# Layer 0's feed-forward: up product scaled by ScalarE, norm weight and Newton steps on GpSimd, down product one turn later

### What is the reference?

```python
EPS = 1e-05
RMS_EPS = 1e-06

def activation_quant(x, num_bits=8):
    qn = -2 ** (num_bits - 1)
    qp = 2 ** (num_bits - 1) - 1
    xf = x.astype(jnp.float32)
    s = qp / jnp.clip(jnp.max(jnp.abs(xf), axis=-1, keepdims=True), EPS, None)
    return (jnp.clip(jnp.round(xf * s), qn, qp) / s).astype(x.dtype)

def weight_quant(w):
    wf = w.astype(jnp.float32)
    s = 1.0 / jnp.clip(jnp.mean(jnp.abs(wf)), EPS, None)
    return (jnp.clip(jnp.round(wf * s), -1.0, 1.0) / s).astype(w.dtype)
...
def rms_norm(x, weight, eps=RMS_EPS):
    xf = x.astype(jnp.float32)
    var = jnp.mean(xf * xf, axis=-1, keepdims=True)
    return weight * (xf * jax.lax.rsqrt(var + eps)).astype(x.dtype)
h = jax.nn.silu(bit_linear(x, w_gate)) * bit_linear(x, w_up)
h = rms_norm(h, ln_weight)
return bit_linear(h, w_down)
```

### What was edited?

The last raw weight pass is clamped before the rounding, and the weight sums are ScalarE's. In the turns ScalarE keeps the scaled up product in SBUF, and the root is exp(-0.5 ln(v)); GpSimd makes h times norm weight (without the root, which the quantizing scale takes in), the Newton steps and the units. Quantize of h is one turn behind the product, its down product another turn; the input of a batch is made two turns ahead. The first six and last four turns are unrolled, the rest is a loop over pairs.

```diff
--- before.py
+++ after.py
@@ -1933,6 +1933,23 @@
     return dve.tensor_scalar(q, tile, ROUND, None, ALU.subtract)
 
 
+class TernaryHalves(Ternary):
+
+
+    def sum_scalar(self, act):
+
+        act.activation(self.q[:, :, :], self.raw[:, :, :], ACT.Abs, accum_out=self.total[:, :]).then_inc(self.summed, 1)
+
+    def vector(self, dve, step, out, guard, eps):
+
+        dve.wait_ge(self.spread, 1)
+        step(dve.tensor_scalar(self.unit[:, :], out, 1.0 / self.count, eps, ALU.mult, guard))
+        step(dve.reciprocal(self.scale[:, :], self.unit[:, :]))
+        step(dve.tensor_scalar(self.raw[:, :, :], self.raw[:, :, :], self.scale[:, :], 1.0, ALU.mult, ALU.min))
+        step(dve.tensor_scalar(self.raw[:, :, :], self.raw[:, :, :], -1.0, ROUND, ALU.max, ALU.add))
+        step(dve.tensor_scalar(self.q[:, :, :], self.raw[:, :, :], ROUND, None, ALU.subtract))
+
+
 def L0_ffn(kit):
 
     nc, bank = kit.nc, kit.bank
@@ -1942,36 +1959,55 @@
     with ExitStack() as ctx:
         ph = Phase(kit, ctx, "L0f")
         pre_norm, leaving, weights = Norm(ph), Leaving(ph), kit.weights["L0f"]
-        wg, wu, wd = Ternary(ph, "wg", C, F, weights), Ternary(ph, "wu", C, F, weights), Ternary(ph, "wd", FC, D, weights)
+        wg, wu, wd = TernaryHalves(ph, "wg", C, F, weights), TernaryHalves(ph, "wu", C, F, weights), TernaryHalves(ph, "wd", FC, D, weights)
         lnw = weights.lnw
         q, qT = ph.sb("q", [128, D], BF16), ph.sb("qT", [128, C, 128], BF16)
-        peak, scale, peak_h = ph.sb("peak", [128, 1]), ph.sb("scale", [128, 1]), ph.sb("peak_h", [128, 1])
-        unit = ph.sb("unit", [128, 2])
-        gate, h, square = ph.sb("gate", [128, F]), ph.sb("h", [128, F]), ph.sb("square", [128, F])
-        sig = ph.sb("sig", [128, F])
-        ssum, rms, rms_eps = ph.sb("ssum", [128, 1]), ph.sb("rms", [128, 1]), ph.sb("rms_eps", [128, 1])
+        peak, scale = ph.sb("peak", [128, 1]), ph.sb("scale", [128, 1])
+        unit, unit_g = ph.sb("unit", [128, 2]), ph.sb("unit_g", [128, 2])
+        gate, up, sig, h = (ph.sb(n, [128, F]) for n in ("gate", "up", "sig", "h"))
+        hl = ph.sb("hl", [128, 2, F])
+        ssum, rms, newton = ph.sb("ssum", [128, 2]), ph.sb("rms", [128, 2]), ph.sb("newton", [128, 1])
+        rms_eps, level, inv_levels = (ph.sb(n, [128, 1]) for n in ("rms_eps", "level", "inv_levels"))
+        peak_h, scale_h, unit_h = ph.sb("peak_h", [128, 1]), ph.sb("scale_h", [128, 1]), ph.sb("unit_h", [128, 2])
         hq, hqT = ph.sb("hq", [128, F], BF16), ph.sb("hqT", [128, FC, 128], BF16)
         dve_own, weights_ready, eps_made = ph.sem("dve_own"), ph.sem("weights_ready"), ph.sem("eps_made")
         q_ready, q_turned, qT_ready = ph.batch_sem("q_ready"), ph.batch_sem("q_turned"), ph.batch_sem("qT_ready")
         gate_made, up_made, unit_ready = ph.batch_sem("gate_made"), ph.batch_sem("up_made"), ph.batch_sem("unit_ready")
-        gate_exp, gate_log = ph.batch_sem("gate_exp"), ph.batch_sem("gate_log")
-        gate_ready, h_ready, rms_ready = ph.batch_sem("gate_ready"), ph.batch_sem("h_ready"), ph.batch_sem("rms_ready")
+        gate_exp, gate_log, up_kept = ph.batch_sem("gate_exp", 2), ph.batch_sem("gate_log"), ph.batch_sem("up_kept", 2)
+        product_made = ph.batch_sem("product_made", 2)
+        sig_ready, h_ready, hl_ready = ph.batch_sem("sig_ready"), ph.batch_sem("h_ready"), ph.batch_sem("hl_ready")
+        squared, rms_log, rms_ready, refined = (ph.batch_sem(n) for n in ("squared", "rms_log", "rms_ready", "refined"))
+        peak_ready, left, pool_own = ph.batch_sem("peak_ready"), ph.batch_sem("left"), ph.sem("pool_own")
         hq_ready, hq_turned, hqT_ready, y_made = ph.batch_sem("hq_ready"), ph.batch_sem("hq_turned"), ph.batch_sem("hqT_ready"), ph.batch_sem("y_made")
-        squared, banks_read = ph.batch_sem("squared"), ph.batch_sem("banks_read")
+        FIRST, LAST = -2, B + 2
+
+        def turns(eng, turn):
+
+            for t in range(FIRST, 4):
+                turn(t, t % 2, t)
+            with eng.Fori(0, (B - 6) // 2) as i:
+                for odd in range(2):
+                    turn(i * 2 + (4 + odd), odd, 4 + odd)
+            for t in range(B - 2, LAST):
+                turn(t, t % 2, t)
+
+        live = lambda t: 0 <= t < B
         block = ctx.enter_context(nc.Block())
+
         @block.tensor
         def _(pe):
             for i, w in enumerate((wg, wu, wd)):
                 w.tensor(kit, pe, bank[i][:, 0:1])
             pe.wait_ge(weights_ready, 1)
 
-            def front(b, first=False):
-
+            def turn_q(b):
                 pe.wait_ge(q_ready.sem, q_ready.after(b))
                 turn_bf16(kit, pe, bank[0][:, 0:128].bitcast(BF16), q, C).then_inc(q_turned.sem, 1)
+
+            def rise(b, first):
                 pe.wait_ge(qT_ready.sem, qT_ready.after(b))
                 if not first:
-                    pe.wait_ge(banks_read.sem, banks_read.after(b - 1))
+                    pe.wait_ge(product_made.sem, product_made.after(b - 1))
                 for w, banks, made in ((wg, bank[1:3], gate_made), (wu, bank[3:5], up_made)):
                     for i in range(2):
                         for k in range(C):
@@ -1979,121 +2015,211 @@
                                              start=(k == 0), stop=(k == C - 1))
                     last.then_inc(made.sem, 1)
 
-            def back(b):
+            def turn_h(b):
                 pe.wait_ge(hq_ready.sem, hq_ready.after(b))
                 turn_bf16(kit, pe, bank[5][:, :].bitcast(BF16), hq, FC).then_inc(hq_turned.sem, 1)
+
+            def fall(b, first):
                 pe.wait_ge(hqT_ready.sem, hqT_ready.after(b))
+                if not first:
+                    pe.wait_ge(left.sem, left.after(b - 1))
                 for k in range(FC):
                     last = pe.matmul(bank[6][:, 0:D], hqT[:, k, :], wd.q[:, k, :], start=(k == 0), stop=(k == FC - 1))
                 last.then_inc(y_made.sem, 1)
 
-            front(0, first=True)
-            with pe.Fori(0, B - 1) as b:
-                front(b + 1)
-                back(b)
-            back(B - 1)
+            def turn(t, odd, at):
+                if live(at + 1):
+                    rise(t + 1, first=(at + 1 == 0))
+                if live(at - 2):
+                    fall(t - 2, first=(at - 2 == 0))
+                if live(at - 1):
+                    turn_h(t - 1)
+                if live(at + 2):
+                    turn_q(t + 2)
+
+            turns(pe, turn)
 
         @block.scalar
         def _(act):
             act.wait_ge(eps_made, 1)
-
-            def front(b):
+            for w in (wg, wu, wd):
+                w.sum_scalar(act)
+
+            def keep_q(b):
                 act.wait_ge(q_turned.sem, q_turned.after(b))
                 act.copy(qT[:, :, :], bank[0][:, 0:128].bitcast(BF16)).then_inc(qT_ready.sem, 1)
 
-            def sigmoid(b):
+            def square(b, odd):
+                act.wait_ge(h_ready.sem, h_ready.after(b))
+                act.activation(sig[:, :], h[:, :], ACT.Square, accum_out=ssum[:, odd:odd + 1]).then_inc(squared.sem, 1)
+
+            def rise(b):
+                act.wait_ge(unit_ready.sem, unit_ready.after(b))
                 act.wait_ge(gate_made.sem, gate_made.after(b))
-                act.wait_ge(unit_ready.sem, unit_ready.after(b))
                 for i in range(2):
-                    ins = act.activation(gate[:, i * 512:(i + 1) * 512], bank[1 + i][:, :], ACT.Exp, scale=unit[:, 0:1])
-                ins.then_inc(gate_exp.sem, 1)
+                    act.activation(gate[:, i * 512:(i + 1) * 512], bank[1 + i][:, :], ACT.Exp, scale=unit[:, 0:1]).then_inc(gate_exp.sem, 1)
+                act.wait_ge(up_made.sem, up_made.after(b))
+                for i in range(2):
+                    act.activation(up[:, i * 512:(i + 1) * 512], bank[3 + i][:, :], ACT.Copy, scale=unit[:, 1:2]).then_inc(up_kept.sem, 1)
+
+            def gate_logarithm(b):
                 act.wait_ge(gate_exp.sem, gate_exp.after(b))
-                act.activation(sig[:, :], gate[:, :], ACT.Ln, bias=1.0).then_inc(gate_log.sem, 1)
+                act.activation(gate[:, :], gate[:, :], ACT.Ln, bias=1.0).then_inc(gate_log.sem, 1)
+
+            def square_logarithm(b, odd):
+                act.wait_ge(squared.sem, squared.after(b))
+                act.activation(rms[:, odd:odd + 1], ssum[:, odd:odd + 1], ACT.Ln, bias=rms_eps[:, :], scale=1.0 / F).then_inc(rms_log.sem, 1)
+
+            def gate_sigmoid(b):
                 act.wait_ge(gate_log.sem, gate_log.after(b))
-                act.activation(sig[:, :], sig[:, :], ACT.Exp, scale=-1.0).then_inc(gate_ready.sem, 1)
-
-            def batch(b, last=False):
-                act.wait_ge(h_ready.sem, h_ready.after(b))
-                act.activation(square[:, :], h[:, :], ACT.Square, accum_out=ssum[:, :]).then_inc(squared.sem, 1)
-                act.wait_ge(squared.sem, squared.after(b))
```

(182 more changed lines are left out.)

### What did one profiled run look like?

How to read it: one execution, slowest core, us unless ns; L and a number is a source line. 1 busy time by engine, 2 the same in 40 slices (tenths; PEclk the granted TensorE clock), 3 DMA queues, 4 the chain that set the end, 5 groups by cost and what they waited for, 6 DMA issues and landing times. The chain is left out here.

```text
span 3667.4 us, 76638 instructions
## 1 busy us (share of the span) xinstructions
PE 3012.6 (82%) x28335; PEld 2124.4 (58%) x28336; DVE 2337.3 (64%) x6171; ACT 1624.9 (44%) x4064; POOL 372.6 (10%) x461
## 2 busy tenths in 40 slices
PE   7899999934378799999999999658776889976998
PEld 6566666511156466666666566436554777764786
DVE  6654555488868576676676666677677128846663
ACT  2244444457634455555555555313365224422341
POOL 2100000000033011111111111000011000000110
PEclk9899999955589799999999999879899999989899
DMA  3000000000040000000000000200000000000803
GB/s 101 24 24 23 17 24 15 2 0 0 9 147 12 4 2 1 3 1 1 3 1 1 3 1 2 87 14 0 8 11 6 0 1 1 0 28 26 224 33 108
DMA packets 94866, 88.76 MB, mean 24 GB/s; under 512 B 17440, under 2 KB 83680, under 8 KB 94176
## 3 DMA queue, kind: packets, MB, share of 16 engines
q1 hardware_dynamic: 88496, 77.74, 7.1%
q10 hardware_dynamic: 5808, 7.41, 0.6%
q0 software_dynamic: 384, 1.05, 0.1%
HBM read 77.79 MB, written 8.39 MB: 23 GB/s over the span
## 5 line engine op out<-in xcount | busy, mean ns | idle before, releaser
L3170 PE MATMUL bank<-L1w_w,L1x_xqT 128*128 128x512 f32 x640 | 304.5, 599 | 2.1 <-DVE L1x_xqT L3438 2.1
L3444 DVE TENSOR_REDUCE L1x_ssq<-L1x_square 128x4 f32<-128x512 f32 x192 | 131.5, 685 | 185.6 <-ACT L1x_square L3297 179.7
L1048 DVE TENSOR_REDUCE L0x_top<-bank 128x4 f32<-128x512 f32 x256 | 159.1, 684 | 103.2 <-PE bank L974 100.1
L1033 ACT ACTIVATE L0x_P<-bank,L0x_level 128x512 f32<-128x512 f32 x256 | 155.1, 688 | 156.6 <-PE bank L994 156.6
L3396 POOL TENSOR_TENSOR L1x_square<-L1x_square,L1x_total 128x512 f32<-128x512 f32 x128 | 133.1, 1040 | 604.2 <-DVE L1x_total L3472 604.2
L890 DVE TENSOR_TENSOR x_sb<-x_sb,bank 128x256 f32 (+1 forms) x112 | 47.0, 419 | 231.3 <-PE bank L208 188.0
L3321 ACT ACTIVATE L1x_square<-bank,L1x_top 128x128 f32<-128x128 f32 x512 | 182.0, 375 | 19.7 <-DVE L1x_top L3466 19.7
L3231 PE MATMUL bank<-L1w_wp,L1x_catb 128*128 128x256 bf16 x1536 | 188.4, 273 | 0.1
L3297 ACT ACTIVATE L1x_square<-bank 128x512 f32<-128x512 f32 x192 | 114.8, 598 | 146.8 <-PE bank L3170 146.8
L3170 PEld LDWEIGHTS bank<-L1w_w,L1x_xqT 128*128 128x128 f32 x640 | 115.4, 192 | 99.5 <-issue 95.2
L3327 ACT COPY L1x_PT<-bank 128x512 f32<-128x512 f32 x128 | 76.0, 594 | 216.2 <-PE bank L3214 216.2
(11 more groups left out here) (656 smaller groups left out, 7288.6 us busy)
## 6 DMA issues: line engine op xcount, KB each, us to landing
L0x_mask<-in_maskrows SPq DMA_DIRECT2D x16, 512.0 KB, 3.6
L3f_wgu<-in_L_ffn_Wg SPq DMA_DIRECT2D x8, 704.0 KB, 9.0
L3f_wgu<-in_L_ffn_Wu SPq DMA_DIRECT2D x8, 704.0 KB, 10.4
L1a_wp_quarter<-in_L_xattn_wproj SPq DMA_DIRECT2D x4, 1024.0 KB, 6.2
L3x_ctxT<-in_ctxT SPq DMA_DIRECT2D x32, 128.0 KB, 2.1
L3f_wd<-in_L_ffn_Wd SPq DMA_DIRECT2D x8, 512.0 KB, 8.9
turned_sends<-L3r_sendT ACTq DMA_DIRECT2D x16, 256.0 KB, 2.0
L3e_sends<-turned_sends SPq DMA_DIRECT2D x16, 256.0 KB, 2.9
```

What stands on the lines that cost most here:

```text
L1033: act.activation(self.P[:, i % 2, r, :], self.work_bank[r][:, :], ACT.Exp, bias=self.level[:, :]).then_inc(self.p_ready.sem, 1)
L1048: dve.tensor_reduce(self.top[:, s, 16 * c + 4 * r:16 * c + 4 * r + 4], self.work_bank[r][:, :].rearrange("p (h k) -> p h k", h=4), X, ALU.max,
L3170: last = pe.matmul(made_bank[n % 4][:, :], inputs(SOURCE[n], k), w[:, k, 4 * n:4 * n + 4, :], start=(k == 0), stop=(k == C - 1))
L3444: dve.tensor_reduce(ssq[:, 4 * n:4 * n + 4], square[:, (n + 2) % 3, :].rearrange("p (h e) -> p h e", h=4), X, ALU.add).then_inc(sum_ready. ...
```

### How long did it take before?

| what | value |
|---|---|
| time, median of 3 runs | 3669.77 us (3666.87 to 3670.79) |
| the profiled execution | 3669.14 us, span 3667.4 us |
| granted TensorE clock, whole span | 0.919 |
| busy, whole span | PE 3012.6, DVE 2337.3, ACT 1624.9, POOL 372.6 us |
| weights made (first sum to last clamp) | 734.05 to 755.6 us |
| busy from 773 to 992 us (219 us, fifteen turns) | DVE 190.79, ACT 165.54, PE 99.03, POOL 0.00 us; granted clock 0.57 |
| last addition to x in the phase | 1001.02 to 1001.50 us |

### What was predicted before the run?

ScalarE was to bound the turn at about 10.6 us; fifteen turns saving 60 us and about 1 us from the weight sums were put at some 59 us off 3669.8. It expected 3611 us, range 3598 to 3634.

### Did it help?

The edit saved 1.5% of the run time.

| | before | after |
|---|---|---|
| time, median (lowest to highest), 4 runs each | 3670.28 us (3666.87 to 3672.94) | 3612.66 us (3610.09 to 3618.32) |
| ratio after / before, 95% interval | | 0.9845 (0.9829 to 0.986) |
| span of the profiled execution | 3667.4 us | 3608.3 us |
| one turn, squares to squares | (988.3 - 769.0) / 15 = 14.62 us | (926.6 - 767.8) / 15 = 10.59 us |
| VectorE busy in a turn | 12.7 us | 136.42 / 157 of it = 9.20 us |

The kernel is 57.6 us faster. The first view of the changed kernel is of tile L0f_h (all turn figures of the table come from this view and the next): ns min/median/max, first and last start in us, forms.

What follows compares the result with a forecast made beforehand.

Steps and rivals of the forecast that it cites:

- The limit moves from VectorE to ScalarE, at 10.6 us a turn: Layer 0's feed-forward turns: VectorE limits the 14.62 us turn before; after the change ScalarE does, at about 10.6 us.
- ScalarE's busy time: Per turn: 11.04 us less 2.57 for two table loads, plus 1.30 for copies and 0.29 for a column operation: 10.1 us.
- 0.5 us was allowed for gaps: Per turn on ScalarE: 10.1 us busy becomes 10.6 us with gaps.
- VectorE needs 8.5 us busy: Per turn: scalings, norm-weight pass and about nine column operations leave VectorE, 4.3 us less; 8.5 us busy, 9.5 with gaps.
- GpSimd's 4 to 5 us a turn: One 1024-column product of 2.1 us and eight column operations of about 0.25 us each, claimed off the critical path.
- a slower VectorE: In the turns: VectorE slows while GpSimd works; a 15.5 us turn, 3683 us in all; chance of slower 0.03.
- Fifteen turns save 60 us: Layer 0's feed-forward: fifteen turns, each 4.0 us shorter, save 60 us.
- The weight sums win 1 us: Before the turns: weight sums move to ScalarE, but VectorE waits for the root behind them; about 1 us won.
- the way in and the tail are as before: Before and after the turns: way in as long as before, copies against early preparation; tail unchanged too.
- The feared way to be slower: In the turns: ScalarE's 10.6 us no longer overlaps the bank hand-off; a 15.5 us turn, 3683 us; chance of slower 0.03.

### Why was the prediction nearly right in its time, and where it was off?

**What set the result.** The kernel went from 3670.3 to 3612.7 us, 57.6 us, because one turn of layer 0's feed-forward went from 14.62 to 10.59 us: 60.5 us over fifteen turns. With the work moved off VectorE and nothing else, a turn took 13.75 us and the kernel 3654.9 (the kernel before took 3673.8 beside these runs); with the new order and the two table loads less, but the work on VectorE, 13.43 us and 3654.2; neither alone gives as much as a third of what a turn gains. With moves and order, but four table loads, a turn took 12.56 us and the kernel 3644.0. In the unchanged order VectorE prepares the next input only behind h, and TensorE, ScalarE and VectorE then follow one another; a relieved VectorE waited 2.4 us a turn for the sigmoid and 1.4 for GpSimd's product. In the changed kernel that work belongs to other turns, so busy time counts most, and ScalarE has the most of it. That the late root needs the new order too is argued and not shown: it comes as exp(-0.5 ln) behind the sigmoid, some 8.5 us after the start of its squares, and a quantize in the same turn would have to wait for it. No run had the moves and the two loads less in the old order.

**The limit moves from VectorE to ScalarE, at 10.6 us a turn.** The turn was 10.59 us and putting two table loads back on ScalarE lengthened it by 1.97 us, so ScalarE is the limit, though VectorE's late h adds to it. That the turn came out to the hundredth is luck: two terms were off and cancelled. ScalarE's busy time was forecast as 10.1 us and is 9.63, and 0.5 us was allowed for gaps where 0.96 are left, 0.78 of them a wait for h. The busy term missed that neighbouring operations of ScalarE overlap by some 0.09 us (a sigmoid of 1.06 us from 860.16 us, the next operation at 861.13) unless a table load stands between, and two loads are gone: added up one by one, the operations of a turn take 11.50 us before and 10.47 after, against 11.04 and 9.63 us busy, so 0.46 us overlapped before and 0.84 after. The Trainium skill, ScalarE: Activation LUTs, section What ACT_TABLE_LOAD costs, says that back-to-back ACTIVATEs overlap by about 93 ns; the trace agrees. The same section of the Trainium skill gives a switch of tables 1283 ns for the load and about 1380 ns of drain, which makes an estimate of 5.3 us for two. The first number is this trace's; the second does not show here: ScalarE's operation ahead of a load ends at 866.65 us, the load runs from 866.67 to 867.95 and the logarithm starts at 867.96, and two loads more cost 1.97 us.

**VectorE needs 8.5 us busy.** It was busy 9.20 us. The step that failed is that GpSimd's 4 to 5 us a turn (measured: 4.67) are off the critical path. They hold VectorE up: its one-column scale of h, an operation with two tensors in SBUF as inputs, took 1219 ns in the mean, and in every turn beside GpSimd's 1024-column product it ended with that product. With GpSimd multiplying 2 columns only, the same operation took 160 ns, VectorE was busy 8.43 us a turn, as forecast, and the turn was 10.27 us. So the hold cost 0.31 us a turn, 5 us of the phase. The Trainium skill, GPSIMD Engine Reference, section Specifications, says that GpSimd's SBUF interfaces are shared with VectorE, and that VectorE's instructions contend when they have two SBUF inputs or run in a mode with two ports. By that rule the scale, which reads its own tile and the root's as tensors, is held and the operations with one tensor ahead of it are not; the trace agrees (0.21 and 0.17 us, in the same product's time). That it is the second tensor that counts is read from these rows; no run changed the inputs alone. The forecast named a slower VectorE as a way to a turn of 15.5 us, and gave it no price in the likeliest case.

**Fifteen turns save 60 us.** Measured 60.5. The forecast then added about 1 us for the weights and nothing for the rest, which is 61, and wrote 59; its own terms give 3609 us and not the 3611 it forecast; measured were 3612.7.

**The weight sums win 1 us, the way in and the tail are as before.** The weights alone took 19.85 us for 21.57, 1.7 us won, with VectorE waiting 4.1 us for the root behind ScalarE's three sums. From the last weight to the first squares it was 1.4 us longer: ScalarE now does two copies of the up product, 1.27 us, ahead of the logarithm, and the first batch has nobody to hide them. So the way in as a whole was 0.3 us shorter, for 1. The tail was 0.6 us longer, for 0: there exp(-0.5 ln) needs two loads of its own where the square root needed one, and GpSimd's steps follow.

**What the forecast didn't hold.** Behind the phase the program took 2.1 us longer. The largest difference is one later stage, with 178.5 us before and 182.1 after, at a granted clock of 0.99 and 0.96 (of full speed). It was 182.0 to 182.2 in all four experiments too, also in the one that kept the old order of turns (granted clock 0.96 there), and the same matmul of 128x512 went from 379 to 392 ns in the mean. The stage's own instructions are unchanged; what the clock followed is open.

**The feared way to be slower**, ScalarE held up by the one set of banks, didn't come: it waited 1.5 us in fifteen turns before the up copies. It is the next limit, at 0.4 us a turn, once h is in time.

### What carries over to other kernels?

When one engine sets a loop at 14.6 us, count the second one's busy time and the line of hand-offs inside one turn before taking work from the first: here the moves alone bought 0.9 us of the 4.0, as the line of hand-offs stood at 13.7. Spread dependent steps over more turns and take work off at the same time; then the turn comes close to the busy time of the fullest engine, here 10.6 us with 9.6 busy. And when a wide two-input product goes to GpSimd, look at which operation of VectorE runs beside it: even one on a single column, if it reads two tensors, may last until the product ends.

### What did the runs show that was not expected?

- The hold-up works both ways. In the changed kernel GpSimd's one-column step of some 0.27 us took 1.31 us from 861.70 while VectorE's two-input product of 1024 columns ran from 861.73 to 862.96 us; its mean over the turns was 686 ns.

```profile
861.70 1.31 POOL L2118 TENSOR_SCALAR L0f_ssum<-L0f_ssum,L0f_newton 128x1 f32<-128x1 f32 x1
861.73 1.23 DVE L2185 TENSOR_TENSOR L0f_h<-L0f_sig,L0f_h 128x1024 f32<-128x1024 f32 x1
```

- GpSimd's product of 1024 columns took 2359 ns in the changed kernel, more than twice the 1040 ns of its 512-column row before. The kernel before had a 1024-column product in another stage that already showed it:

```profile
L3390 POOL TENSOR_TENSOR L1x_PT<-xn,L1w_in_inv 128x1024 bf16<-128x1024 f32 x16 | 37.7, 2353 | 1.3
```

- A table load of 1283 ns costs about its own length and no more: two of them back in each turn raised ScalarE's busy time by 2.57 us and the turn by 1.97, as ScalarE had waited 0.78 us for h before and now waits 0.2.
- The changed kernel's turns are not even: from 819.9 us on, in the loop over pairs, short ones of 10.3 us and long ones of 11.3 alternate, and ScalarE waits 0.5 us for h in the short ones and 1.4 in the long. VectorE's product starts 0.5 us late in every second turn, with nothing in the profile that it waits for. With GpSimd's wide product taken out the turns are 10.24 and 10.37 us.
